# Constant products in TensorE's entry waits, and the last four gates moved between VectorE and GpSimd

**Profiler page.** The page is one execution under the profiler, slowest core; times in us unless marked ns, Lnnn a source line. Parts: engine busy times, 40 slices in busy tenths (PEclk is TensorE's granted clock), DMA queues, the critical chain, the costliest instruction groups (busy, mean ns, idle before and its releaser), DMA issues.

```text
span 838.0 us, 19239 instructions
## 1 busy us (share of the span) xinstructions
PE 802.9 (96%) x5914; PEld 732.5 (87%) x5914; DVE 760.1 (91%) x2665; ACT 739.9 (88%) x1320; POOL 411.9 (49%) x396
## 2 busy tenths in 40 slices
PE   5899999999999999999999999999999999999993
PEld 3698899999999999999999999999999999988863
DVE  6999989989899899999899898998999899999987
ACT  4788999989998899988999899988999899988875
POOL 3444445444544454445444454544454454556778
PEclk9899999999999999999999999999999999999996
DMA  5110101000010100101010100101000000000002
GB/s 152 42 51 2 46 1 35 3 23 23 2 36 2 45 2 3 33 2 45 1 36 2 45 1 2 36 2 45 1 23 15 1 2 2 1 19 9 2 4 98
DMA packets 26264, 18.76 MB, mean 22 GB/s; under 512 B 4354, under 2 KB 22195, under 8 KB 26164
## 3 DMA queue, kind: packets, MB, share of 16 engines
q1 hardware_dynamic: 25300, 16.95, 7.1%
q10 hardware_dynamic: 864, 0.59, 0.2%
HBM read 15.43 MB, written 2.10 MB: 21 GB/s over the span
## 4 chain that ended last, share of the span: by engine, by line
PE 79%; DVE 9%; ACT 6%; issue 3%; POOL 1%; DMA 1%; SPq 1%; POOLq 0%; DVEq 0%; ACTq 0%
PE down_ps L764 21%; PE att_ps L725 6%; PE small_ps L695 6%; PE up_ps L754 5%; PE up_ps L756 5%; PE up_ps L755 5%; PE t_ps L673 4%; PE t_ps L732 4%; PE kq_ps L685 3%; PE kq_ps L686 3%; PE kq_ps L687 3%; DVE z_lo L1052 3%; ACT z_hi L919 2%; PE up_ps L716 2%; PE small_ps L703 2%
## 5 line engine op out<-in xcount | busy, mean ns | idle before, releaser
L764 PE MATMUL down_ps<-w_use,hid 128*128 128x128 f32 x2048 | 259.4, 275 | 0.7 <-ACT hid L870 0.7
L764 PEld LDWEIGHTS down_ps<-w_use,hid 128*128 128x128 f32 x2048 | 244.0, 192 | 2.2 <-ACT hid L870 1.8
L1070 POOL TENSOR_TENSOR res_ffn<-z_tm,g_ffn 128x512 f32<-128x512 f32 x64 | 81.8, 1278 | 235.5 <-DVE k_e L1183 230.8
L1059 POOL TENSOR_TENSOR res_att<-z_tm,g_att 128x512 f32<-128x512 f32 x64 | 82.4, 1288 | 153.3 <-DVE h L1010 142.5
L870 ACT ACTIVATE hid<-up_ps 128x512 f32<-128x512 f32 x192 | 113.8, 594 | 19.1 <-PE up_ps L756 11.7
L1022 DVE BATCH_NORM_STATS2 st<-h 128x6 f32<-128x128 f32 x504 | 107.4, 276 | 0.1
L925 ACT ACTIVATE z_tm<-h,shift,rstd 128x128 f32<-128x128 f32 x248 | 102.2, 486 | 1.5 <-DVE shift L1039 1.5
L1073 POOL TENSOR_TENSOR res_ffn<-res_ffn,ffn_row 128x512 f32<-128x512 f32 x64 | 84.0, 1313 | 5.0
L754 PE MATMUL up_ps<-z_hi,w_hi 128*128 128x512 f32 x192 | 86.1, 448 | 0.2
L1062 POOL TENSOR_TENSOR res_att<-res_att,att_row 128x512 f32<-128x512 f32 x64 | 82.3, 1286 | 5.0
L685 PE MATMUL kq_ps<-w_kq_hi,zq_hi 128*128 128x256 f32 x256 | 82.0, 320 | 1.5 <-DVE zq_lo L963 1.5
(11 more groups left out here) (224 smaller groups left out, 1960.4 us busy)
## 6 DMA issues: line engine op xcount, KB each, us to landing
raw_w<-in_L_attn_W SPq DMA_DIRECT2D x15, 256.0 KB, 4.4
out_y<-gate_tm SPq DMA_DIRECT2D x8, 256.0 KB, 2.1
bias_bc<-in_L_attn_c SPq DMA_DIRECT2D x7, 256.0 KB, 4.2
x_tm<-in_L_attn_x SPq DMA_DIRECT2D x3, 512.0 KB, 7.6
raw_rows<-in_L_attn_be SPq DMA_DIRECT2D x15, 64.0 KB, 4.0
raw_g<-in_L_attn_g SPq DMA_DIRECT2D x14, 64.0 KB, 3.2
x_tm<-in_L_attn_x SPq DMA_DIRECT2D x2, 256.0 KB, 3.5
raw_rows<-in_L_attn_bo SPq DMA_DIRECT2D x8, 64.0 KB, 3.5
```

The lines of the kernel that those rows point to most:

```text
L764: last = nc.tensor.matmul(down_ps[:, t, :], hid[:, j, t * P:(t + 1) * P], w2_use[:, j, :], start=(j == 0), stop=(j == FC - 1))
```

**Old kernel.**

| what | us |
|---|---|
| median of 3 runs (lowest to highest) | 839.96 (839.2 to 841.47) |
| the profiled execution: its own time, and its span | 839.73, 838.0 |
| busy: PE, DVE, ACT, POOL | 802.9, 760.1, 739.9, 411.9 |
| entry: the 12 key and query products of the second unit, at a granted clock of 0.50 | 20.91 to 23.81 |
| entry: the 12 of the third unit, at 1.00 | 30.18 to 31.84 |
| entry: TensorE's first feed-forward product | starts 39.27 |
| tail: DVE's statistics of sequence 7 (L1252 on `down_ps`) | start 814.63 |
| tail: POOL from its first gate product to the end of the affine of sequence 5, without a pause | 813.42 to 826.30 |
| tail: ACT's last Ln and Exp (L947, L949), table load, first Silu | 823.75, 824.31, 825.61 |
| tail: DVE's final affines of sequences 6 and 7 (L1236, L1241) | 824.33 to 828.83 |
| tail: POOL's last sum, which the stores of sequences 4 and 7 wait for | ends 834.88 |

**Computes.**

```python
xn = layernorm(x)
for each of 8 layers:
    q, k, v = phi(h @ wq + bq), phi(h @ wk + bk), h @ wv + bv    # phi = elu + 1, 16 heads of 8
    att = q (k^T v) / (q . sum(k) + 1e-6)
    h = ln(h + att @ wo + bo) * g1 + be1
    h = ln(h + gelu(h @ w1 + c1) @ w2 + c2) * g2 + be2
s = ln(h) * gf + bef
y = relu(z @ W_down[idx] + b_down[idx]) @ W_up[idx] + b_up[idx]  # z = ln(xn); idx: the best expert of each sequence
out = x + s * silu(y * probability_of_idx)
```

**Modification.** In the entry TensorE gets 36 products of two constant matrices (128x128, f32), written into `att_ps` where nothing is held: 8 ahead of the first fold, 5 behind the first state transpose, 7 behind the transposed vectors, then 3, 4 and 4 in the period of unit 0, and 2 and 3 in that of unit 1, where TensorE also waits for `h1_s` behind the first fold of W1. In the tail sequence 4 goes from GpSimd to VectorE. For sequences 4 and 5 Silu writes back into its PSUM bank, and VectorE multiplies there. The two short `tl_m` and `tl_sh` pairs go from VectorE to GpSimd. The last Ln and Exp pair on ScalarE becomes two pairs, one for each sequence, and the order of the stores becomes 0, 1, 2, 4, 5, 3, 6, 7.

```diff
--- before.py
+++ after.py
@@ -152,13 +152,12 @@
             g_ps_s g_sb_s kv_ps_s blk_s kvo_ps_s kvo_sb q_ks_s den_s den_e_s rden_s qn qn_ps qn_fm
             t2a t2m t1a t1m att_done h1_s st1_s mv1_s h2_s st2_s mv2_s st3_s mv3_s lnv_s rstd_s mr_s shift_s
             z1n t1_ps z1hi_s z1lo_s up gelu down z2n
-            fin_in fin_rows y_a y_s zf_n last_c y_d fin_c fin_tail gate_tail fin_mul fin_ready out_sent
+            fin_in fin_rows y_a y_s zf_n last_c y_d fin_c fin_tail gate_tail fin_mul fin_ready fin_gated out_sent
             tl_st_s tl_mv_s tl_ln_s tl_r_s tl_mr_s tl_sh_s ew_scaled""".split()
         s = {n: sem(n) for n in names}
         y_ready, expert_in = ([sem(f"{n}{w}") for w in range(SEQS)] for n in ("y_ready", "expert_in"))
 
-        FIN_POOL, GATE_POOL = 6, 5
-        fin_gated = [sem("fin_gated_pool"), sem("fin_gated_dve")]
+        FIN_POOL, GATE_POOL = 6, 4
 
         LOADS_A, LOADS_B = 8 * 16, 8 * 16
 
@@ -232,8 +231,14 @@
 
 
 
+        def pe_keep_busy(pe, products):
+
+            for _ in range(products):
+                nc.tensor.matmul(att_ps[:, 0, :], ident[:, :], centre[:, :], start=True, stop=True)
+
         def pe_fold_att_first(pe):
             pe.wait_ge(s["const_ready"], CONSTS_EARLY)
+            pe_keep_busy(pe, 8)
             pe.wait_ge(s["raw_a0"], 3 * 16)
             nc.tensor.matmul(up_ps[1][:, 0:3 * D], centre[:, :], raw_att[:, :, :].rearrange("p a d -> p (a d)"),
                              start=True, stop=False)
@@ -632,7 +637,8 @@
             act.wait_ge(s["e_up"], i + 1)
             if i == TANH:
                 act.wait_ge(s["gate_bc_ready"], 2)
-            nc.scalar.activation(gate_tm[:, w, :, :], e_up_bank[i], ACT.Silu,
+            out = gate_tm[:, w, :, :] if w < GATE_POOL or w in tail_ps else e_up_bank[i]
+            nc.scalar.activation(out, e_up_bank[i], ACT.Silu,
                                  scale=gate_bc[:, w:w + 1]).then_inc(s["gated"], 1)
 
 
@@ -809,7 +815,7 @@
                 return s["gate_bc_ready"], 2
             return None
 
-        def pe_period(pe, l, b, between=None):
+        def pe_period(pe, l, b, between=None, behind_kvo=0, behind_queries=0, behind_state=0):
             p, att, ln1, ffn, ln2, proj, state = stages(l, b)
             keys = p + 1 if att else UNITS
             if ffn:
@@ -841,6 +847,8 @@
                 if b == 0:
                     pe.wait_ge(s["wo_ready"], l + 1)
                 pe_kvo(pe, p)
+            if behind_kvo:
+                pe_keep_busy(pe, behind_kvo)
             if ffn:
                 pe_down(pe, p - 2, (2,))
             if p == UNITS - 1:
@@ -851,12 +859,16 @@
                 pe_z1_transpose(pe, p - 1, p + 2 if state else UNITS)
             if att:
                 pe_qn_transpose(pe, p)
+            if behind_queries:
+                pe_keep_busy(pe, behind_queries)
             if ffn:
                 pe_down(pe, p - 2, (3,))
             if state:
                 if ln1:
                     pe.wait_ge(s["z1lo_s"], p)
                 pe_state_transpose(pe, p + 2, (b + 2) % SEQS)
+            if behind_state:
+                pe_keep_busy(pe, behind_state)
             if att:
                 pe_att(pe, p)
 
@@ -1202,7 +1214,7 @@
         FIRST_LAST = UNITS - SEQS
 
 
-        tail_ps = {6: small_ps, 7: down_ps}
+        tail_ps = {6: small_ps[:, :, :], 7: down_ps[:, :, :]}
 
         def dve_h2_tail(dve, u):
             dve.wait_ge(s["down"], u + 1)
@@ -1255,11 +1267,13 @@
             for t in range(TT):
                 nc.vector.bn_aggr(tl_mv[:, slot * TT + t, :], tl_st[:, slot * TT + t, :]).then_inc(s["tl_mv_s"], 1)
 
-        def dve_tail_shift(dve, first, last, calls):
+        def pool_tail_shift(pool, first, last, calls):
             c = slice(first * TT, last * TT + TT)
-            nc.vector.tensor_tensor(tl_m[:, c], tl_mv[:, c, 0], tl_r[:, c], ALU.mult).then_inc(s["tl_mr_s"], 1)
-            dve.wait_ge(s["tl_mr_s"], calls)
-            nc.vector.tensor_tensor(tl_sh[:, c], ones[:, c], tl_m[:, c], ALU.subtract).then_inc(s["tl_sh_s"], 1)
+            pool.wait_ge(s["tl_r_s"], calls)
+            pool.sem_inc(s["pool_waited"], 1)
+            nc.gpsimd.tensor_tensor(tl_m[:, c], tl_mv[:, c, 0], tl_r[:, c], ALU.mult).then_inc(s["tl_mr_s"], 1)
+            pool.wait_ge(s["tl_mr_s"], calls)
+            nc.gpsimd.tensor_tensor(tl_sh[:, c], ones[:, c], tl_m[:, c], ALU.subtract).then_inc(s["tl_sh_s"], 1)
 
         def dve_final_norm(dve, w):
             dve.wait_ge(s["shift_s"], UNITS - 1)
@@ -1269,9 +1283,6 @@
                                         ALU.mult, ALU.add).then_inc(s["zf_n"], 1)
 
 
-
-        def gated_by(w):
-            return (0, w) if w < GATE_POOL else (1, w - GATE_POOL)
 
         def pool_final_affine(pool, w, gain=True, bias=True):
             if gain:
@@ -1288,24 +1299,25 @@
             else:
                 engine.wait_ge(s["gated"], w - TANH + 1)
 
-        def final_gate(ns, engine, w):
-            i, n = gated_by(w)
-            gate_ready(engine, w)
-            engine.wait_ge(s["fin_ready"], w + 1)
-            ns.tensor_tensor(gate_tm[:, w], gate_tm[:, w], z_tm[:, w], ALU.mult).then_inc(fin_gated[i], 1)
-
-        def final_residual(ns, engine, w):
-            i, n = gated_by(w)
-            engine.wait_ge(fin_gated[i], n + 1)
-            ns.tensor_tensor(gate_tm[:, w], gate_tm[:, w], x_tm[:, w], ALU.add).then_inc(y_ready[w], 1)
+        def pool_final_gate(pool, w):
+            gate_ready(pool, w)
+            pool.wait_ge(s["fin_ready"], w + 1)
+            nc.gpsimd.tensor_tensor(gate_tm[:, w], gate_tm[:, w], z_tm[:, w], ALU.mult).then_inc(s["fin_gated"], 1)
+            pool.wait_ge(s["fin_gated"], w + 1)
+            nc.gpsimd.tensor_tensor(gate_tm[:, w], gate_tm[:, w], x_tm[:, w], ALU.add).then_inc(y_ready[w], 1)
 
         def dve_gate_tail(dve, w):
-            bank = tail_ps[w]
+
             gate_ready(dve, w)
-            dve.wait_ge(s["fin_tail"], TT * (w - 5))
-            nc.vector.tensor_tensor(bank[:, :, :], gate_tm[:, w], bank[:, :, :], ALU.mult).then_inc(s["gate_tail"], 1)
-            dve.wait_ge(s["gate_tail"], w - 5)
-            nc.vector.tensor_tensor(gate_tm[:, w], bank[:, :, :], x_tm[:, w], ALU.add).then_inc(y_ready[w], 1)
+            if w in tail_ps:
+                bank, factor = tail_ps[w], gate_tm[:, w]
+                dve.wait_ge(s["fin_tail"], TT * (w - 5))
+            else:
+                bank, factor = e_up_bank[w], z_tm[:, w]
+                dve.wait_ge(s["fin_ready"], w + 1)
+            nc.vector.tensor_tensor(bank, factor, bank, ALU.mult).then_inc(s["gate_tail"], 1)
+            dve.wait_ge(s["gate_tail"], w - GATE_POOL + 1)
+            nc.vector.tensor_tensor(gate_tm[:, w], bank, x_tm[:, w], ALU.add).then_inc(y_ready[w], 1)
 
         def dve_period(dve, l, b, early=None, between=None, gap=None):
             p, att, ln1, ffn, ln2, proj, state = stages(l, b)
@@ -1421,7 +1433,7 @@
                     sp.dma_start(ew_up[0:HID, b, :], W_up[bass.ds(e, 1)].rearrange("a h d -> h (a d)")).then_inc(expert_in[b], 16)
                     sp.dma_start(ew_up[HID:HID + 1, b, :], b_up[bass.ds(e, 1)]).then_inc(expert_in[b], 16)
 
-                for w in (0, 1, 2, 3, 5, 6, 4, 7):
+                for w in (0, 1, 2, 4, 5, 3, 6, 7):
                     sp.wait_ge(y_ready[w], 1)
                     sp.dma_start(out_dram[:, w], gate_tm[:, w]).then_inc(s["out_sent"], 16)
                 sp.wait_ge(s["out_sent"], 16 * SEQS)
@@ -1483,24 +1495,30 @@
                 pool_period(pool, L, 1)
                 pool_final_affine(pool, 2)
                 pool_last_affine(pool, 5)
+                pool_tail_shift(pool, S_F3, S_F4, 1)
                 for w in range(2):
-                    final_gate(nc.gpsimd, pool, w)
-                    final_residual(nc.gpsimd, pool, w)
+                    pool_final_gate(pool, w)
+                pool_tail_shift(pool, S_F5, S_F5, 2)
                 for w in range(3, FIN_POOL):
                     pool_final_affine(pool, w)
                 for w in range(2, GATE_POOL):
-                    final_gate(nc.gpsimd, pool, w)
-                    final_residual(nc.gpsimd, pool, w)
+                    pool_final_gate(pool, w)
 
             @block.tensor
             def _(pe):
                 pe_fold_att_first(pe)
                 pe_state_transpose(pe, 0, 0)
+                pe_keep_busy(pe, 5)
                 pe.wait_ge(s["qk_ready"], 2)
                 pe_period(pe, -1, SEQS - 1)
                 pe_cols(pe)
-                pe_period(pe, 0, 0)
-                pe_period(pe, 0, 1, lambda: pe_fold_w1_first(pe))
+                pe_keep_busy(pe, 7)
+                pe_period(pe, 0, 0, lambda: pe_keep_busy(pe, 3), 4, 0, 4)
+
+                def first_fold():
+                    pe_fold_w1_first(pe)
+                    pe.wait_ge(s["h1_s"], 1)
+                pe_period(pe, 0, 1, first_fold, 2, 3, 0)
                 for b in range(2, SEQS):
```

(14 more changed lines are left out.)

**Predicted.** TensorE was taken as busy nearly all the time between entry and tail, so entry gains reach the end one for one and the tail adds its own: 839.96 - 1.2 - 1.4 = 837.4 us, between 836.0 and 838.9.

**Outcome.** Run time stayed within half a per cent, down by 0.38%.

The kernel takes 836.95 us (median of 8, 835.93 to 839.26), where the kernel before takes 840.0 us beside it (median of 8, 839.2 to 842.03). The ratio is 0.9962 with a 95% interval of 0.9952 to 0.9972, so 3.1 us were gained. One repeat, with 7 runs against 25, gave 0.9962 again (0.9947 to 0.9978). Its median was 838.26 us beside 840.31 us; the quotient of these two medians alone is 0.9976, inside the interval, so the repeat alone bounds the gain only to between 1.8 and 4.5 us.

A forecast was written before the change was run, and what follows sets the result against it.

The forecast's parts named there:

- The tail's steps: Tail: final affines end near 827.1 instead of 828.83 on VectorE, 827.6 on GpSimd; both engines' gates end near 832.8.
- The entry's two steps: Entry: full clock at key and query products closes VectorE's idle 0.58 us; at 37.16 up to 0.7 us less; together 1.2.
- The tail's term: Tail: 2.1 us gained up to the last sum, a third store takes back about 0.7, leaving 1.4 us.
- VectorE's idle 0.58 us: Entry, before L1183: VectorE's only idle time there, which faster key and query products (2.9 to 1.66 us) can close.
- The second step of the entry: Entry at 37.16: only TensorE works on the chain; transposes and attention products at full clock take up to 0.7 us less.

**Why the prediction was right in its total, and where a step failed.**

The forecast was 837.4 us, from 1.2 us in the entry and 1.4 in the tail. Measured were 836.95 us and 3.1 us in all: 1.9 in the tail and about 1.0 in the entry. The tail's steps held but for two durations. The entry's two steps failed in the traces, so that its gain came near the forecast is luck as far as the runs show.

**The main cause is GpSimd's last gate in the tail.** Before the change GpSimd had no pause before its gates of sequences 2, 3 and 4 and ended last. One gate takes it 2.6 us, or 3.3 beside VectorE's sum with both inputs in SBUF, and VectorE 1.33 us with an input in a PSUM bank. With the gate of sequence 4 moved to VectorE, the products of 4 and 5 in PSUM banks and the new order of the stores, and nothing else, the stretch from the start of the last down products to the end fell from 29.2 to 27.8 us, and the kernel to a ratio of 0.9978 (0.9968 to 0.9989). About half of these 1.4 us is the last sum, which ended 25.3 us behind that start instead of 26.1; the other half is that one store stands behind it instead of two (2.5 us instead of 3.1). The gate, the banks and the order of the stores were not tried apart. With the whole tail the stretch is 27.3 or 27.4 us in all four traces that have it, and with this tail alone the kernel took 0.9973 of the time before (0.9963 to 0.9983).

**The tail's term was too small: 1.4 us forecast, 1.9 in the traces.** The way there was right: the final affines end 18.2 us behind the start of the last down products, and 18.3 were forecast. Two durations were put too high. A gate on VectorE takes 1.33 us instead of 1.4, and the short pairs cost GpSimd 0.9 us (0.20 for one instruction, 0.45 for a pair) instead of about 1.3. So both engines end 23.5 us behind that start instead of 24.0. The rest from the last sum to the end was 3.8 us, as the third store had been counted.

**The short pairs are worth something only beside the moved gate.** With the pairs alone on GpSimd the tail took 30.0 us, 0.8 more than before, since GpSimd ended last; behind the moved gate the pairs, with the split of the last Ln and Exp, took it from 27.8 to 27.4. The two parts were not tried apart there. They brought the last sum forward by 1.8 us (25.3 to 23.5), and most of that was lost again behind it: three stores then wait for the last sums, which take 3.8 us to the end of the span, where one store takes 2.5. The sum of sequence 6 is done 1.3 us before that of sequence 3 but is stored behind it. With these two stores exchanged only two would be left, an estimated 0.7 us less by the same steps (3.1 against 3.8); no such kernel was run.

**In the entry the size was about right and the reasons were not.** The forecast was that products in the waits keep the clock up, so that the key and query products run at full clock and VectorE's idle 0.58 us closes. In all four traces with the products the clock is 0.50 to 0.52 from 20 to 24 us. From 24 to 28 us it is 0.71, 0.99, 0.83 and 1.00 with them, and 0.85, 1.00, 0.96 and 1.00 in the four traces without, so no effect of them is seen there either. The mechanism behind that step does exist: in the trace with only the new tail the clock rose near 21.3 us, and the idle time closed. But that trace has no such product. In two of the three traces with all 36 products three of them, at half clock, held back the product with `w_o` by 1.28 us, so that VectorE idled 1.25 and 1.21 us; in the third the clock had just risen, they took 0.66 us, and VectorE idled 0.17.

The second step of the entry, up to 0.7 us from a full clock at the transposes at 37 us, failed too, measured against the trace of before. The clock did rise there (0.64 to 1.00) and the transposes took 0.66 us instead of 1.11, but VectorE set the pace: between its copies of `g_sb` of units 1 and 2 lay 13.21 us before the change (29.38 to 42.59), and 13.36, 13.18, 13.11 and 13.17 us in the four traces with the products. The clock is worth something there only in executions where TensorE falls further behind. Its next product with `k_phi` started 10.7 us behind the copy of unit 1 before the change (29.38 to 40.04), and VectorE waited for nothing. With only the new tail, in the same entry, it was 10.9 us, VectorE waited 0.25 us for TensorE near 43 us, and the copy of unit 3 came 11.71 us behind the one of unit 2 instead of 11.47. With only the short pairs moved, again in that entry, these were 11.4, 0.79 and 12.23 us. With the products the clock was 1.00 and the distance from copy to copy 11.47 or 11.48 us in all four traces. But the clock was 1.00 in one of the four traces without them too, so that the products prevent this loss is argued and not shown.

Still, the times show a gain: with the products and the wait for `h1_s` behind the fold alone the ratio was 0.9988 (0.9978 to 0.9998), about 1.0 us. Where it arises stays open, and so does whether that wait has a part in it, as it was not tried alone. The loss just named is 0.8 us in one of the four traces of the old entry, 0.2 in a second and none in the other two, about 0.25 on average, so it doesn't account for 1.0. The traced executions with all 36 products took 839.26, 838.61 and 840.43 us, each more than the median of its kernel (836.95, 838.26 and 839.47), so they are poor witnesses of a gain. The mean clocks don't settle it: six of the other seven executions of the whole change have 0.990 to 0.992, the traced one 0.988, but the twelve with the changed entry alone have a median of 0.987, the same as the kernel before beside them. Without the 11 products of the period of unit 0 the kernel took 837.29 us and kept the ratio (0.9960), so the gain doesn't hang on those.

The Trainium skill, "TensorE: Matmul & The Clock Gate", section "What's actually happening", says that the number of slow products at a kernel's start varies from run to run, since the activity window runs freely. The traces agree in that the clock of the same products varies: of the four traces with one and the same entry, without the constant products, three had their clock from 20 to 24 us at 0.50 (the kernel before), 0.50 (with only the gates moved) and 0.84 (with only the new tail). In the fourth (with only the short pairs moved) the record reads 1.00, but its key and query products start 0.21 us apart until 22.80, as at half clock, and 0.16 apart behind that; here the distances contradict the record.

**What to carry to other kernels.**

When two engines share the last pieces of work, add up each engine's remaining queue and move pieces until both end together; moving small work onto the engine that ends last is a loss (+0.8 us here) and turns into a gain only once that engine has been relieved. Count what stands behind the last piece as well: with one, two and three stores behind the last sum the rest took 2.5, 3.1 and 3.8 us. Filler products cost their whole time when they stand ahead of real work that others wait for, and at half clock nearly twice as much (three products took 1.28 us, and 0.66 at full clock), so they belong only in waits that are longer than they are in every trace. Before you count a faster TensorE in a stretch, check whether another engine has any idle time there, and in more than one trace: in four traces of one entry VectorE waited 0.79 and 0.25 us for a slow TensorE in two, and not at all in the other two.

**What the runs showed of the hardware.**

- Two short operations on VectorE that began behind the start of a GpSimd product lasted until that product's end. `tl_sh` (128x8) took 1.19 us on VectorE (813.52 to 814.71) beside a GpSimd product that ended at 814.68, and 0.20 us on GpSimd. In the entry after the change, one `den_e` took 1.04 us (33.24 to 34.28) instead of 0.18, beside a GpSimd product that ended at 34.23.
- Both engines were slower where VectorE had two inputs in SBUF: its sum took 1.63 us and GpSimd's product 1.71. With one input in a PSUM bank they took 0.69 and 1.27 us side by side. The Trainium skill, "GPSIMD Engine Reference", section "1. Specifications", names VectorE instructions with two SBUF inputs as ones that contend for the shared interfaces. The trace agrees.
- The granted clock in the profile can miss a stretch. In the trace with the short pairs alone on GpSimd it reads 1.00 from 20 to 24 us, while the key and query products start 0.21 us apart until 22.80, as they do at 0.50; at full clock they are 0.12 apart. First its window, then its timeline:

```profile
20.00:24.00 4.00, 3.48 (x19) 3.29 (x18) 3.66 (x10) 2.60 (x7) 0.00 (x0) 1.00 0.00 0
```
```profile
21.31 0.41 PE L685 MATMUL kq_ps<-w_kq_hi,zq_hi 128*128 128x256 f32 x1
21.52 0.41 PE L686 MATMUL kq_ps<-w_kq_lo,zq_hi 128*128 128x256 f32 x1
21.73 0.41 PE L687 MATMUL kq_ps<-w_kq_hi,zq_lo 128*128 128x256 f32 x1
```

  Here the distance of equal products was the surer reading of the clock.
